# The last bias added on POOL, the 64-column chunk in front of the last full one, and blocks 22 and 23 turned in other banks

### What does this kernel compute?

```python
emb = segment_sum(typed_linear(x[src], W_w, etype), dst)
x1  = layernorm(x + elu(emb + x @ W_res + b_res))
h = relu(batch_norm(conv(x1, W1, b1)))
h = relu(batch_norm(conv(h, W2, b2)))
h = relu(conv(h, W3, b3))
h = conv(h, W3, b3)
out = layernorm(x1 + h)      # conv(h) = D^-1/2 (A+I) D^-1/2 (h @ W) + b
```

### Which lines change?

In the tail, `b3` is loaded once as a row on all partitions, and POOL adds it to the `x1` rows when they are back on chip; ACT's pass over the chunks (`with_bias`) is gone and PE turns `S` itself. `x1` comes back in three loads, the second after the first. The chunk of 64 columns goes to the sixth place and the sixth full chunk to the last; PE's adding of blocks 17 to 20 is put ahead of each chunk's last four; the last group's output is shared by ACT and DVE. In the first stage, blocks 22 and 23 are turned, and multiplied by W1, in banks 1 and 0 of `acc`, between the edge sums; block 22's product moves into block 23's embedding. The second early source of round 23 goes from after tile 8 to after tile 14, part of the chunk work on block 21 goes to the end of round 24, and ACT gets one exponential ahead of block 24's. Declarations of semaphores and tiles, and the same bookkeeping elsewhere, are left out.

```diff
         def turned(m, late):
-            if is_at(m, NB - 2):
-                return acc[:, 0, 0:F]
+            if isinstance(m, int) and NB - 3 <= m < NB - 1:
+                return acc[:, NB - 2 - m, 0:F]
             return pst[:, 2, :] if late else acc[:, 4, 0:F]
 
         def y_of(m, late):
-            if is_at(m, NB - 2):
-                return acc[:, 0, F:2 * F]
+            if isinstance(m, int) and NB - 3 <= m < NB - 1:
+                return acc[:, NB - 2 - m, F:2 * F]
             return pst[:, 3, :] if late else acc[:, 5, 0:F]
...
+        def chunk_at(p):
+            return p if p < NCH - 2 else 2 * NCH - 3 - p
+
+        def blocks_at(p):
+            return min(4, NB - 4 * chunk_at(p))
...
+            pool.wait_ge(s_b3, 16)
+            for rows, a, e in ((x1a, 0, 4), (x1a, 4, 8), (x1a, 8, 12), (x1a, 12, S1), (x1b, 0, 3), (x1b, 3, NB - S1)):
+                if rows is x1a:
+                    pool.wait_ge(k_xe, 32 if a < 8 else 48)
+                else:
+                    pool.wait_ge(k_x1l, 16)
+                nc.gpsimd.tensor_tensor(rows[:, a:e, :], rows[:, a:e, :],
+                                        b3_row[:].unsqueeze(1).to_broadcast([P, e - a, F]), ALU.add).then_inc(k_xb, 1)
...
-            sp.dma_start(x1a, x1_dram[0:S1 * P, :].rearrange("(c p) f -> p c f", p=P)).then_inc(k_x1l, 16)
+            sp.dma_start(x1a[:, 0:8, :], x1_dram[0:8 * P, :].rearrange("(c p) f -> p c f", p=P)).then_inc(k_xe, 16)
+            sp.wait_ge(k_xe, 32)
+            sp.dma_start(x1a[:, 8:S1, :], x1_dram[8 * P:S1 * P, :].rearrange("(c p) f -> p c f", p=P)).then_inc(k_xe, 16)
             sp.dma_start(x1b, x1_dram[S1 * P:NPAD, :].rearrange("(c p) f -> p c f", p=P)).then_inc(k_x1l, 16)
             for g in range(NGR):
                 sp.wait_ge(k_fo, g + 1)
-                if g < NGR - 1:
-                    sp.dma_start(out[g * 512:(g + 1) * 512, :].rearrange("(c p) f -> p c f", p=P),
-                                 of[:, g % OB, :].rearrange("p (c f) -> p c f", f=F)).then_inc(k_out[g % OB], 16)
+                c = chunk_at(g)
+                if g == NGR - 1:
+                    sp.wait_ge(k_fd, 1)
+                if c < NGR - 1:
+                    sp.dma_start(out[c * 512:(c + 1) * 512, :].rearrange("(c p) f -> p c f", p=P),
+                                 of[:, g, :].rearrange("p (c f) -> p c f", f=F)).then_inc(k_out[g % OB], 16)
                 else:
-                    sp.dma_start(out[g * 512:N, :], of[0:LAST, g % OB, 0:F]).then_inc(k_out[g % OB], 16)
+                    sp.dma_start(out[c * 512:N, :], of[0:LAST, g, 0:F]).then_inc(k_out[g % OB], 16)
...
+                if older:
+                    finish_y(j - 2, late)
                 if last:
                     finish_exp(j - 1)
                     finish_roots(j - 1)
                     residual(j)
-                if older:
-                    finish_y(j - 2, late)
...
+            nc.scalar.activation(mx[:, 0:1], eps[:], ACT.Exp)
...
-                if g >= OB:
-                    act.wait_ge(k_out[g % OB], 16 * (g // OB))
-                for k in range(w):
-                    v = nc.scalar.activation(of[:, g % OB, k * F:(k + 1) * F], wf[:, g % 4, k * F:(k + 1) * F],
+                for k in range(w // 2 if g == NGR - 1 else w):
+                    v = nc.scalar.activation(of[:, g, k * F:(k + 1) * F], wf[:, g % 4, k * F:(k + 1) * F],
                                              ACT.Identity, bias=nshift[:, g % 4, k:k + 1], scale=sdf[:, g % 4, k:k + 1])
                 v.then_inc(k_fo, 1)
...
-            def with_bias(g):
-                w = min(512, NPAD - 512 * g)
-                act.wait_ge(k_se, NCH * 3 + g + 1)
-                if g >= 2:
-                    act.wait_ge(k_ft, g - 1)
-                nc.scalar.activation(U[:, (g % 2) * 512:(g % 2) * 512 + w], S[:, 512 * g:512 * g + w], ACT.Identity,
-                                     bias=cols[:, 6:7], scale=1.0).then_inc(k_fa, 1)
-            act.wait_ge(k_jd, NJ * 3)
-            act.wait_ge(k_x1s, 16 * NB + 16)
-            for g in range(NGR + 2):
+            for g in range(NGR + 1):
                 if g < NGR:
-                    with_bias(g)
-                if 1 <= g <= NGR:
-                    roots(g - 1)
-                if g >= 2:
-                    outputs(g - 2)
+                    roots(g)
+                if g:
+                    outputs(g - 1)
...
+                if last:
+                    finish_low(j - 2, True)
                 if not first:
                     finish_stats(j - 1)
-                if last:
-                    finish_low(j - 2, True)
...
+            def halves():
+
+                g = NGR - 1
+                for k in (2, 3):
+                    v = nc.vector.tensor_scalar(of[:, g, k * F:(k + 1) * F], wf[:, g % 4, k * F:(k + 1) * F],
+                                                mvf[:, g % 4, k, 0:1], sdf[:, g % 4, k:k + 1], ALU.subtract, ALU.mult)
+                v.then_inc(k_fd, 1)
+
+            def rows_with_bias(g):
+                dve.wait_ge(k_xb, min(g + 1, 6))
+                rows(g)
+
+            def evacuate_at(p):
+                c = chunk_at(p)
+                dve.wait_ge(k_ch, NCH * 3 + p + 1)
+                stt(S[:, span(c)], acc[:, c, 0:width(c)], scl[:, 12:13], disB[:, span(c)], ALU.mult,
+                    ALU.mult).then_inc(k_se, 1)
+            evacuate_at(0)
+            evacuate_at(1)
+            rows_with_bias(0)
+            evacuate_at(2)
+            rows_with_bias(1)
+            rows_with_bias(2)
+            for p in (3, 4):
+                evacuate_at(p)
+                rows_with_bias(p)
+            evacuate_at(5)
+            evacuate_at(6)
+            rows_with_bias(5)
+            rows_with_bias(6)
             scales(NGR - 1)
+            halves()
...
-                if is_at(m, NB - 1):
-                    pe.wait_ge(k_yl, m)
-                elif late:
+                if late and not is_at(m, NB - 1) and not is_at(m, NB - 2):
                     pe.wait_ge(k_hbx, m)
                 for t in range(T):
                     nc.tensor.matmul(pst[:, 1, :], Zs[:, t, :], Ww[:, t, :], start=(t == 0), stop=False)
-                if is_at(m, NB - 1):
-                    finish_y(NB - 2, True)
+                if is_at(m, NB - 1) or is_at(m, NB - 2):
+                    finish_y(m - 1, True)
                 nc.tensor.matmul(pst[:, 1, :], hbr, Wres[:], start=False, stop=False)
...
             def finish_turn(m, late):
                 pe.wait_ge(k_ob, m + 1)
-                if is_at(m, NB - 2):
-                    pe.wait_ge(k_zs, 2 * NB - 1)
+                if is_at(m, NB - 2) or is_at(m, NB - 3):
+                    pe.wait_ge(k_zs, 2 * NB - 1 if is_at(m, NB - 2) else 2 * NB - 2)
                 elif late:
...
-                if late and not is_at(m, NB - 2):
+                if late and not is_at(m, NB - 2) and not is_at(m, NB - 3):
...
+                    if i == B_ENDS and last:
+                        pe.wait_ge(k_yl, NB - 2)
+                        early_chunks(NB - 4, [0], range(1, 4))
                     if i == (B_ENDS if last else 4) and older:
                         finish_turn(j - 2, late)
-                    if i == B_ENDS and last:
-                        early_chunks(NB - 4, [0], range(1, 4))
                     if i == (B_ENDS if last else 4 if late else 6) and not first:
                         embed(j - 1, late)
                     if i == B_ENDS and last:
                         early_chunks(NB - 4, [0], range(4, 6))
-                        early_chunks(NB - 4, [1])
+                        early_chunks(NB - 4, [1], range(1, 3))
                         residual_turn(j, True)
-                        finish_y(j - 2, late)
-                    if i == 8 and late and not last:
+                    if i == (14 if is_at(j, NB - 2) else 8) and late and not last:
                         source(1)
                     if i == 8 and older and not last:
                         finish_y(j - 2, late)
@@ -1740,15 +1772,18 @@
                     nc.tensor.matmul(acc[:, 4, 0:3 * F], ones[:], wtmp, start=True, stop=True).then_inc(k_wp, 1)
...
+            early_chunks(NB - 4, [1], range(3, 6))
+            pe.wait_ge(k_yl, NB - 1)
             take_partial()
             finish_turn(NB - 2, True)
             embed(NB - 1, True)
             late_chunk(0, range(SPARED, NB - 3))
             pe.wait_ge(k_yl, NB)
+            late_chunk(NCH - 1, range(0, 9))
             finish_turn(NB - 1, True)
             late_chunk(0, [NB - 3, NB - 2])
             finish_y(NB - 1, True)
-            late_chunk(NCH - 1, range(0, NB - 2))
+            late_chunk(NCH - 1, range(9, NB - 2))
             pe.wait_ge(k_yl, NB + 1)
 
             def keep_awake(n):
...
             def turn_rows(g):
-                w = min(4, NB - 4 * g)
-                pe.wait_ge(k_fa, g + 1)
+                w, c = blocks_at(g), chunk_at(g)
```

(67 more changed lines are left out.)

### Where does the old version spend its time?

The page is one execution under the profiler, slowest core; times in us unless marked ns, Lnnn a source line. Parts: engine busy times, 40 slices in busy tenths (PEclk is TensorE's granted clock), DMA queues, the critical chain, the costliest instruction groups (busy, mean ns, idle before and its releaser), DMA issues.

```text
span 812.4 us, 17394 instructions
## 1 busy us (share of the span) xinstructions
PE 663.3 (82%) x4408; PEld 404.0 (50%) x4408; DVE 479.0 (59%) x2220; ACT 282.7 (35%) x538; POOL 411.3 (51%) x428
## 2 busy tenths in 40 slices
PE   0287888887776777877688889879999999999994
PEld 0155555555555545555455545555455455455442
DVE  6856999999999899989733333335211630140145
ACT  3131555555544555545422222242211030120125
POOL 6777777777777777777777777750000000000000
PEclk9997888888898899889889999989999999999997
DMA  7422222222222222222222222212000000000022
GB/s 196 135 56 57 61 59 59 59 58 57 60 59 56 58 57 58 57 59 56 59 59 59 58 55 60 61 47 88 1 0 0 0 1 0 0 1 0 0 81 83
DMA packets 30683, 41.26 MB, mean 51 GB/s; under 512 B 9661, under 2 KB 21882, under 8 KB 30514
## 3 DMA queue, kind: packets, MB, share of 16 engines
q0 software_dynamic: 13712, 27.55, 13.3%
q1 hardware_dynamic: 15196, 11.09, 4.5%
q10 hardware_dynamic: 1734, 2.14, 1.0%
HBM read 35.68 MB, written 5.06 MB: 50 GB/s over the span
## 4 chain that ended last, share of the span: by engine, by line
PE 44%; POOL 28%; issue 12%; DVE 9%; DMA 4%; ACT 2%; DVEq 1%; ACTq 0%; POOLq 0%
POOL R L978 25%; PE acc L1783 18%; PE acc L1673 7%; PE acc L1802 5%; DMA R<-scaled_rows,row_col 4%; PE pst L1546 3%; DVE R L1327 2%; PE pst L1762 2%; DVE R L1325 2%; POOL A L978 2%; PE acc L1600 2%; PE acc L1642 2%; DVE R L1336 1%; POOL A L1946 1%; PE acc L1572 1%
## 5 line engine op out<-in xcount | busy, mean ns | idle before, releaser
L978 POOL DMA_INDIRECT R<-scaled_rows,row_col x399 | 385.5, 966 | 121.6 <-issue 116.7
L1673 PE MATMUL acc<-R 128*128 128x384 f16 (+13 forms) x1402 | 213.2, 285 | 59.6 <-DMA R<-scaled_rows,row_col 55.6
L1325 DVE TENSOR_SCALAR R<-iota,gcol 128x128 f16<-128x128 f16 x625 | 164.7, 268 | 16.1 <-PE acc L1642 11.3
L1327 DVE TENSOR_SCALAR R<-iota,gcol 128x125 f16<-128x125 f16 x625 | 172.0, 280 | 0.0
L1673 PEld LDWEIGHTS acc<-R 128*128 128x128 f16 x1402 | 110.0, 105 | 100.6 <-issue 30.9
L1336 DVE TENSOR_SCALAR R<-iota,rel_col 128x384 f16<-128x384 f16 x416 | 133.3, 332 | 34.0 <-PE acc L1673 32.2
L1783 PE MATMUL acc<-A,Yhl 128*128 x784 | 150.6, 353 | 0.0
L1112 ACT ACTIVATE A<-acc 128x500 f32 (+2 forms) x157 | 91.4, 584 | 157.6 <-PE acc L1642 156.3
L1642 PE MATMUL acc<-R 128*128 128x125 f16 x625 | 109.4, 245 | 26.5 <-DVE R L1327 21.2
L819 DVE SCALAR_TENSOR_TENSOR Yhl<-pst,dcc,Yhl 128x128 f32 (+1 forms) x81 | 23.5, 345 | 157.9 <-ACT Yhl L1169 135.6
L1783 PEld LDWEIGHTS acc<-A,Yhl 128*128 x784 | 70.0, 98 | 77.9
(11 more groups left out here) (199 smaller groups left out, 512.4 us busy)
## 6 DMA issues: line engine op xcount, KB each, us to landing
R<-scaled_rows,row_col POOLq DMA_INDIRECT x399
x_rows<-U SPq DMA_DIRECT2D x25, 64.0 KB
R<-degree_roots SPq DMA_DIRECT2D x1, 1600.0 KB, 6.3
U<-in_x_dram SPq DMA_DIRECT2D x24, 64.0 KB
out_dram<-A SPq DMA_DIRECT2D x6, 256.0 KB, 2.7
A<-in_x_dram ACTq DMA_DIRECT2D x2, 420.0 KB, 5.0
scaled_rows<-A SPq DMA_DIRECT2D x2, 420.0 KB
A<-in_x_dram ACTq DMA_DIRECT2D x2, 360.0 KB, 6.7
```

What stands on the lines that cost most here:

```text
L978: pool.indirect_dma_start(out=where[0:n, i, :], out_offset=None, in_=rows[:, :], in_offset=bass.IndirectOffsetOnAxis(ap=index[0:n], axis=0 ...
L1325: nc.vector.tensor_scalar(aoh[:, t % AHS, 0:P], iota16[:, 0:P], lo_col[:, bass.ds(c, 1)], None, ALU.is_equal)
L1327: nc.vector.tensor_scalar(aoh[:, t % AHS, P:P + KEYS], iota16[:, 0:KEYS], key_col[:, bass.ds(c, 1)], None, ALU.is_equal).then_inc(k_ao, 1)
L1673: v = nc.tensor.matmul(acc[:, h % 2, (c0 - HALF * h) * T:(c1 - HALF * h) * T], rows[:, i, part * F:(part + 1) * F], oh[:, i % OHS, (c0 - b ...
```

### How fast was the old version?

| | |
|---|---|
| time, median of 3 runs | 812.59 us (811.59 to 813.09) |
| profiled execution, its own time | 814.34 us |
| its span | 812.4 us |
| PE busy | 663.3 us (82%) |
| DVE busy | 479.0 us (59%) |
| ACT busy | 282.7 us (35%) |
| POOL busy | 411.3 us (51%) |
| chain that ended last, by engine | PE 44%; POOL 28%; issue 12%; DVE 9%; DMA 4%; ACT 2% |

### What did the forecast say?

The prediction took the kernel to be bound by one engine after another; 1.8 us from the tail and 0.7 us from round 24 made 2.5 us, for 810.1 us, with a range of 808.0 to 812.3 us.

### Faster or slower?

The edit hardly moved the run time (-0.49%).

The changed kernel takes 807.87 us (median of 4 runs, 807.24 to 808.08), beside 812.84 us for the kernel before on the same chip (4 runs, 811.59 to 813.99). The ratio is 0.9951, with a 95% interval of 0.9932 to 0.9969. Of 812.59 us that is 4.0 us less, and the interval runs from 2.5 to 5.5 us. The profiled execution of the changed kernel took 807.94 us, with a span of 806.1 us.

What follows compares the result with a forecast made beforehand.

Steps and rivals of the forecast that it cites:

- The wait ahead of the last 24 matmuls: Tail: PE's 1.01 us wait for DVE's low halves would be wholly hidden by 16 matmuls of ready blocks.
- DVE's queue at the fourth chunk: Tail: two groups of rows ahead of one evacuation would cost PE perhaps 0.7 us at the fourth chunk.
- The work behind PE's last sums: Tail: evacuation, two groups, scales and root, and shared output would take some 6.5 us for 8.3.
- The last store: End of the tail: the last store is larger, which would give back 0.3 us.
- POOL's additions: Tail: they would fit under the matmuls; the rival case had them slow DVE.
- Round 24's waits: First stage: PE's 1.05 us wait for ACT before block 22's product and about 0.6 us behind it would go.
- The moved source: Round 23: 2.32 us of matmuls move to the half-clock stretch; loss about 0.9 us if the clock returns sooner.
- The rival: Clock at 0.50 as long as before, round 24 delayed 3.2 us, DVE slowed by POOL: 813.0 us; no separate chance.

### Why was the prediction right, and where it was off?

The main cause: two gains in separate places add up. With only the last convolution changed (the bias on POOL, the order of sums and chunks, the shared output) the kernel took 2.1 us less (ratio 0.9974), with only the first stage's round 24 changed 1.5 us less (0.9982), together 3.6 us of the 4.0 us measured for the whole (0.9951), which went from 812.84 to 807.87 us. The prediction said 2.5 us, 1.8 in the tail and 0.7 in round 24, and 810.1 us from a start at 812.59. The direction and both places were right; 2.5 us is at the small end of the interval of the measured gain (2.5 to 5.5 us). The median of 807.87 us lies 0.13 us under the low end of the range, 808.0 us; the measured ratio on 812.59 us, from which the forecast started, gives 808.6 us, inside it. Most terms of the sum were mis-sized, all but DVE's queue so that the forecast gain came out too small.

**The wait ahead of the last 24 matmuls** was to be hidden by matmuls on ready blocks. Right: PE now runs 32 sums in 7.07 us, and the 1.01 us are gone.

**DVE's queue at the fourth chunk** was to cost PE 0.7 us. It costs 1.75 us, in the changed kernel and with the tail alone. So PE's last sums end 25.49 us after the first of the chunk sums, where it was 24.72 before: 0.77 us later, where the forecast had 0.3 us earlier.

**The work behind PE's last sums** was to shrink from 8.34 to 6.5 us. It shrank to 5.97. With the 64-column chunk last and the bias on POOL it is still 8.06 us: the one-block group is ready on DVE at 799.95 us, while ACT writes an earlier group until 800.86 and has five blocks left. With the small chunk next to last, and all output on ACT, it is 6.74; with the last output shared with DVE, 5.97.

**The last store** was to cost 0.3 us more because it is larger. The end got 0.7 us shorter instead: from the last issue to the end of the span 4.5 us pass before, 3.8 after. Before, the store of 53 rows was issued 0.4 us behind one of 256 KB (807.48 and 807.90 us); now the 256 KB store comes last, 0.9 us behind the small one. In the other profiles it is 4.3 and 4.4 us with the small store last, and 3.2 to 4.0 us with the large one last. Why it is so was not tried: the order of the two stores and their distance changed together.

These three sum to 2.3 us (2.37 + 0.71 - 0.77) in the two traces, and to 2.1 us in the timed runs. That the forecast's 1.8 us came near is in part luck: DVE's queue was mis-sized by 1.05 us one way, the work behind the sums and the store together by 1.5 us the other way.

**POOL's additions** were to fit under the matmuls. They do: two of 512 columns take 2.49 us, and DVE's addition took 0.68 us beside them as without them. The Trainium skill, "GPSIMD Engine Reference", section "1. Specifications", says that POOL shares its way into SBUF with DVE and that they contend where a DVE instruction is in a 2-port mode or has two SBUF inputs; DVE's instructions beside POOL here read at most one wide SBUF tensor, and no slowing shows.

The prediction took the bias on POOL for a side matter, and it is a condition of the tail's gain as the kernel now stands. With the bias back on ACT and all else changed, the kernel took 811.9 us, no faster than before (1.0004, 0.9988 to 1.0019). PE now turns a chunk behind 8 matmuls of another chunk (1.73 us), where it was behind 16 (3.45 us); an evacuation (0.75 us) alone fits under that, evacuation and bias (1.47 us plus the hand-overs) do not when DVE comes late. And with the bias on POOL but the 64 columns last and all output on ACT, the stretch from the chunk sums' begin to the last store was 33.41 us, no shorter than the 33.06 before. So, with PE's new order of sums, neither the bias on POOL nor the new end brings anything without the other; together they bring 1.6 us up to the issue of the store. Either of them with PE's old order, 16 matmuls ahead of each turn, was not run: there the bias on ACT might do no harm.

**Round 24's waits** were to give 1.05 us and 0.6 us. Right in kind and nearly in size: both waits (1.05 and 0.64 us, there again when the tail alone was changed) are gone, and the stretch from block 23's embedding to the last chunks fell by 2.0 us at like clock, from 17.66 to 15.66. A wider stretch doesn't show it: from round 23's first sums to the last chunks it was 33.05 and 31.34 us in two executions with the old first stage, 32.07 and 31.15 in two with the new one. That the gain arrives in the kernel's time rests on the timed runs, 1.5 us (0.6 to 2.4).

**The moved source** was to cost 0.9 us at the low clock, if PE's fuller work brought the clock back sooner. Its ten matmuls did take 4.33 us for 2.32. But no trace shows that fuller work brings the clock back: it was at 0.50 for about 6.9 us before as in the changed kernel (536.3 to 543.2 us, and 531.6 to 538.5), and for 3.4 us with either half alone, so with the old first stage as with the new one. In the changed kernel it only fell earlier, and so was back before block 23's embedding. The rival had the clock low as long as before, as it was in that trace, and a loss of 3.2 us with it that eats all of the gain; such a loss did not come. Round 24's half alone gained 1.5 us, which leaves a cost of 0.5 us out of 2.0 (the interval allows none to 1.4), and with the source alone put back the kernel took 808.1 us (0.9946), the same within the measurement. So a cost of up to some 1.4 us may be there, and its size stays open.

**What is chance in the traces.** The profiled spans differ by 6.3 us. Of that, 2.2 us had been won before round 23's sums began (527.28 against 525.08 us), in rounds that are the same in both; in still earlier ones the changed kernel was ahead by 3.5 us in one and behind by 2.2 us in another (stores of a block at 495.65 and 492.13 us, 176.21 and 178.44 us). Another 0.8 us lies in the first wide convolution, where the clock fell to 0.50 at 574 us before and didn't after; it did fall there in the changed kernel with the source put back, and didn't with the old first stage and the new tail. The rest of the 6.3 us lies where the change acts, 1.0 us from round 23's sums to the last chunks and 2.3 us in the tail. The Trainium skill, "TensorE: Matmul & The Clock Gate", section "What's actually happening", says that the moment at which the clock changes is not tied to the kernel's start and differs from run to run; these traces agree: with the same first stage the clock fell 6.6 us behind round 23's first sums in the changed kernel and 8.8 us behind them with round 24's half alone.

### What carries over to other kernels?

A chain in which several engines hand a tile round has no small parts: with PE's new order of sums, moving a 0.72 us pass off the path and reordering the last chunks each gave nothing alone, and 1.6 us together. Put the smallest piece of work next to last, not last, when the engine that finishes pieces is still busy with a full one (1.32 us here), and share the last full piece between engines that are otherwise through (0.77 us). To read a change of half a per cent, compare stretches between marks that both traces have, and run each half alone: the spans of two single executions differed here by 2.3 us more than the kernels.

### What did the hardware show that was not expected?

The granted clock fell in the last convolution too, in the kernel with the bias on ACT, behind a wait of 2.41 us in an otherwise busy stretch; that cost another 1.2 us on 16 matmuls (4.82 for 3.62 us). In the first wide convolution it fell in some executions and not in others, behind the same wait of 1.49 or 1.50 us. Filling the slow stretch of round 23 with matmuls did not lengthen the kernel measurably, though they took 4.33 us for 2.32.

With the 26.5 KB store issued last, 0.4 us behind a 256 KB one, 4.3 to 4.5 us passed from the last issue to the end of the span, in three kernels. With the 256 KB store last, 0.9 us behind the small one, it was 3.8 to 4.0 us in four others, and 3.2 us in one that had them 1.7 us apart. Whether the order or the distance does it is not shown.
